# A decoder block on eight cores: its one list of steps is laid out anew, with every step kept

**Trace summary.** One profiled execution on the slowest core, in us unless ns is written; L12 is line 12 of the kernel. 1 busy time (PEld: TensorE's weight loads), 2 busy tenths in 40 slices (PEclk: granted clock), 3 DMA queues, 4 the chain that ended last, 5 costly groups with the idle time before them and its releaser, 6 DMA issues.

```text
span 217.6 us, 3986 instructions; the slowest of 8 cores (216.3 to 217.6 us)
## 1 busy us (share of the span) xinstructions
PE 193.8 (89%) x1336; PEld 149.2 (69%) x1336; DVE 165.8 (76%) x284; ACT 152.1 (70%) x446; POOL 124.7 (57%) x156
## 2 busy tenths in 40 slices
...
DMA packets 7463, 16.62 MB, mean 76 GB/s; under 512 B 866, under 2 KB 4850, under 8 KB 6804
## 3 DMA queue, kind: packets, MB, share of 16 engines
...
## 4 chain that ended last, share of the span: by engine, by line
PE 57%; DVE 13%; ACT 12%; POOL 8%; issue 8%; POOLq 0%; DVEq 0%; ACTq 0%
PE y_ps L843 7%; PE u_ps L822 7%; PE bank L723 5%; PE y_ps L684 4%; POOL weighted L1828 4%; PE y_ps L741 3%; DVE state L1413 3%; PE bank L709 3%; ACT c_rows L1279 2%; ACT decay L1233 2%; PE bank L945 2%; PE bank L750 2%; PE y_ps L971 2%; PE bank L871 2%; DVE d_ps L1413 2%
## 5 line engine op out<-in xcount | busy, mean ns | idle before, releaser
L1828 POOL TENSOR_TENSOR weighted<-state,c_rows 128x512 f32<-128x512 f32 x48 | 61.7, 1299 | 13.1 <-PE y_ps L843 8.8
L1804 POOL TENSOR_TENSOR u_sb<-dtx,b_rows 128x512 f32<-128x512 f32 x32 | 41.0, 1286 | 19.1 <-DVE b_rows L1387 15.0
L1413 DVE TENSOR_TENSOR_SCAN state<-decay,u_ps 128x512 f32<-128x512 f32 x32 | 38.6, 1206 | 6.6 <-POOL weighted L1828 2.3
L1233 ACT ACTIVATE decay<-dt,negA 128x127 f32<-128x127 f32 x128 | 40.4, 388 | 2.9 <-DVE state L1413 2.9
L1233 ACT ACTIVATE d_ps<-dt,negA 128x127 f32<-128x127 f32 x128 | 39.3, 355 | 1.9 <-DVE d_ps L1438 1.8
L843 PE MATMUL y_ps<-ident,weighted 128*128 128x128 f32 x256 | 35.6, 276 | 1.7 <-POOL weighted L1828 1.1
L822 PE MATMUL u_ps<-b_diag,dtxT 128*128 128x256 f32 x128 | 33.5, 388 | 3.0 <-DVE state L1413 2.3
L1842 POOL TENSOR_TENSOR ln_rstd<-ln_var,minus_half 128x1 f32<-128x1 f32 x8 | 4.8, 606 | 52.3 <-DVE ln_var L1499 52.3
L843 PEld LDWEIGHTS y_ps<-ident,weighted 128*128 128x128 f32 x256 | 29.3, 143 | 6.7 <-POOL weighted L1828 2.2
L822 PEld LDWEIGHTS u_ps<-b_diag,dtxT 128*128 128x128 f32 x128 | 22.4, 190 | 6.9 <-DVE state L1413 3.1
L1413 DVE TENSOR_TENSOR_SCAN d_ps<-d_ps,u_sb 128x512 f32<-128x512 f32 x16 | 19.5, 1217 | 1.7 <-ACT d_ps L1233 1.0
...
## 6 DMA issues: line engine op xcount, KB each, us to landing
...
```

The lines of the kernel that those rows point to most:

```text
L1233: a = nc.scalar.activation((decay if on_pe(s) else d_ps)[g // 2 % DECAYS][:, e, n, 1:], dt[v % 2][:, chunk(s) + e, 1:], ACT.Exp, scale=neg ...
L1413: nc.vector.tensor_tensor_scan(into, decays, u, 0.0, ALU.mult, ALU.add).then_inc(scanned, 1)
L1804: nc.gpsimd.tensor_tensor(u_sb[g % 2][:, :, :, :], dtx[v % 2][:, chunk(s):chunk(s) + 2, :].unsqueeze(2).to_broadcast([P, 2, 2, W]), b_rows ...
L1828: nc.gpsimd.tensor_tensor(weighted[g % RING][:, :, :, :], state[:, slot(s), :, :].rearrange("p (e n) l -> p e n l", e=2), c_rows[v % 2][:, ...
```

**Old kernel.**

| | us |
|---|---|
| median of 3 runs (lowest to highest) | 220.43 (219.37 to 220.75) |
| the profiled execution's own time | 219.43 |
| its span on the slowest core (all cores) | 217.6 (216.3 to 217.6) |
| TensorE matmul busy | 193.8 (89%) |
| VectorE busy | 165.8 (76%) |
| ScalarE busy | 152.1 (70%) |
| GpSimd busy | 124.7 (57%) |
| chain that ended last: TensorE, VectorE, ScalarE, GpSimd, issue | 57%, 13%, 12%, 8%, 8% |

**Reference program.**

```python
for i in range(2):                                   # two Mamba layers, sequence 256, model 256, inner 512, state 16
    h = layernorm(x, ln_w[i], ln_b[i])
    xc, z = split(h @ in_w.T); xc = silu(conv4(xc) + cb)
    dt, B, C = split(xc @ xp_w.T); dt = softplus(dt @ dtp_w.T + dtp_b)
    state = scan(exp(dt * A) * state + dt * xc * B)  # per channel and state number, over time
    x = x + ((sum_n(C * state) + xc * D) * silu(z)) @ out_w.T
x = layernorm(x0 + layernorm(x))
x = layernorm(x + attention(x, ctx, mask))           # 16 heads of 16
h = silu(conv3(bit_linear(x, w1)))                   # weights scaled by mean |w|, rounded to -1, 0, 1
x = layernorm(x + bit_linear(h, w2))
```

**Modification.** Only `ORDER` differs. Both lists hold the same 739 steps; the relative order of steps of one engine changes in many places through all four visits, in attention and in the feed-forward part. The largest moves are those of the weight preparation, of `project_z` and `copy_z` of visit 0, and of steps that carry a state from one tile to the next. The diff is cut to the stretches around them.

```diff
 ORDER = [
...
-    ("silus", 0), ("convolve", 0, 1), ("sum_weights", 0), ("project_rows", 0), ("copy_rows", 0), ("project_dt", 0),
-    ("softplus", 0), ("turn_rows", 0), ("project_z", 0), ("b_diagonals", 0), ("unit_decay", 0, 0), ("scale_x", 0),
-    ("turn_dtx", 0), ("copy_z", 0), ("unit_decay", 0, 1), ("mask_off",), ("normalise", 1), ("spread_rows", 0),
-    ("copy_dtxT", 0), ("unit_decay", 0, 2), ("turn_x", 1), ("copy_spread", 0), ("unit_input", 0, 0),
-    ("unit_input", 0, 1), ("copy_hT", 1), ("project_keys",), ("scan", 0, 0), ("unit_input", 0, 3), ("scan", 0, 1),
-    ("project_values",), ("copy_keys",), ("unit_input", 0, 5), ("unit_decay", 0, 3), ("mean_weights", 0), ("skip", 0),
-    ("invert_mean", 0), ("quantise_weights", 0, 0), ("unit_decay", 0, 4), ("project_x", 1, 0), ("project_x", 1, 1),
-    ("copy_values",), ("quantise_weights", 0, 1), ("weigh", 0, 0), ("copy_x", 1, 0), ("unit_input", 0, 2),
...
-    ("copy_probs", 0, 5), ("sum_weights", 1), ("turn_gated", 3), ("scores", 0, 3), ("copy_gated", 3),
...
-    ("copy_probs", 0, 6), ("invert_sums", 0), ("mean_weights", 1), ("norm_f_add", 1), ("copy_probs", 0, 7),
...
-    ("quantise_weights", 1, 0), ("middle_tap", 0, 2), ("spread_recip", 1), ("copy_probs", 1, 7),
-    ("quantise_weights", 1, 1), ("silu_first", 0), ("weigh_values", 1, 1), ("quantise_weights", 1, 2),
-    ("copy_recip_rows", 1), ("middle_tap", 0, 3), ("normalise_o", 1), ("outer_taps", 0, 2), ("project_o", 1),
...
+    ("copy_x", 0, 1), ("silus", 0), ("convolve", 0, 1), ("project_rows", 0), ("copy_rows", 0), ("normalise", 1),
+    ("project_dt", 0), ("softplus", 0), ("scale_x", 0), ("turn_rows", 0), ("spread_rows", 0), ("b_diagonals", 0),
+    ("turn_dtx", 0), ("mask_off",), ("copy_dtxT", 0), ("copy_spread", 0), ("unit_decay", 0, 0), ("project_z", 0),
+    ("unit_input", 0, 1), ("unit_decay", 0, 1), ("unit_input", 0, 3), ("turn_x", 1), ("unit_input", 0, 0),
+    ("unit_decay", 0, 2), ("project_keys",), ("scan", 0, 0), ("unit_decay", 0, 3), ("scan", 0, 1),
+    ("unit_decay", 0, 4), ("project_values",), ("copy_z", 0), ("unit_input", 0, 5), ("sum_weights", 0), ("skip", 0),
...
+    ("unit_input", 0, 4), ("weigh", 0, 2), ("unit_decay", 0, 6), ("mean_weights", 0), ("add_unit", 0, 0),
+    ("scan", 0, 4), ("add_unit", 0, 1), ("weigh", 0, 3), ("copy_x", 1, 1), ("add_unit", 0, 2), ("unit_decay", 0, 7),
...
+    ("unit_decay", 0, 9), ("quantise_weights", 0, 0), ("weigh", 0, 4), ("unit_decay", 0, 10), ("convolve", 1, 1),
+    ("scan", 0, 7), ("silus", 1), ("quantise_weights", 0, 1), ("weigh", 0, 5), ("unit_input", 0, 10),
...
+    ("copy_probs", 0, 1), ("unit_decay", 3, 11), ("sum_weights", 1), ("scores", 0, 1), ("add_carry", 3, 11),
...
+    ("add_unit", 3, 14), ("copy_probs", 0, 5), ("add_unit", 3, 15), ("mean_weights", 1), ("gate", 3), ("scores", 0, 3),
...
+    ("invert_mean", 1), ("quantise_weights", 1, 0), ("project_out", 3), ("exps", 0, 7), ("turn_probs", 0, 6),
...
+    ("copy_recip_rows", 1), ("quantise_weights", 1, 1), ("weigh_values", 1, 1), ("quantise_weights", 1, 2),
+    ("linear_1", 0, 1), ("normalise_o", 1), ("tap_first", 0), ("unscale", 0, 1), ("middle_tap", 0, 2),
...
 ]
```

More of the change, by code:

```diff
@@ L146 @@
-    ("weigh", 2, 4), ("unit_input", 2, 10), ("copy_x", 3, 1), ("unit_decay", 2, 9), ("convolve", 3, 0),
-    ("weigh", 2, 5), ("unit_decay", 2, 10), ("scan", 2, 9), ("weigh", 2, 6), ("add_unit", 2, 4), ("unit_decay", 2, 11),
-    ("scan", 2, 10), ("add_unit", 2, 5), ("unit_input", 2, 11), ("add_unit", 2, 6), ("unit_decay", 2, 12),
-    ("project_z", 3), ("weigh", 2, 9), ("unit_input", 2, 13), ("clear_edge", 2, 9), ("scan", 2, 11),
-    ("unit_decay", 2, 13), ("convolve", 3, 1), ("weigh", 2, 7), ("silus", 3), ("offset_x", 0), ("unit_input", 2, 12),
@@ L156 @@
-    ("scale_x", 3), ("unit_input", 2, 15), ("add_unit", 2, 12), ("add_unit", 2, 13), ("clear_edge", 2, 13),
-    ("copy_spread", 3), ("unit_decay", 2, 15), ("turn_dtx", 3), ("scan", 2, 14), ("carry_over", 3, 1),
-    ("copy_dtxT", 3), ("scan", 2, 15), ("weigh", 2, 14), ("unit_decay", 3, 0), ("unit_input", 3, 0), ("weigh", 2, 15),
-    ("unit_decay", 3, 1), ("unit_input", 3, 1), ("add_unit", 2, 14), ("scan", 3, 0), ("add_unit", 2, 15),
-    ("unit_input", 3, 2), ("unit_decay", 3, 2), ("add_carry", 3, 1), ("unit_input", 3, 3), ("gate", 2),
@@ L161 @@
-    ("clear_edge", 2, 15), ("scan", 3, 1), ("turn_gated", 2), ("add_carry", 3, 3), ("copy_gated", 2), ("scan", 3, 2),
-    ("unit_decay", 3, 3), ("unit_input", 3, 5), ("project_out", 2), ("unit_decay", 3, 4), ("carry_over", 3, 2),
-    ("scan", 3, 3), ("weigh", 3, 0), ("unit_decay", 3, 5), ("add_out", 2), ("skip", 3), ("weigh", 3, 1),
-    ("statistics_f", 0), ("unit_input", 3, 4), ("unit_decay", 3, 6), ("norm_f", 0), ("root_f", 0),
-    ("unit_input", 3, 6), ("add_carry", 3, 5), ("unit_decay", 3, 7), ("norm_f_add", 0), ("weigh", 3, 2),
@@ L166 @@
-    ("statistics_1", 0), ("add_unit", 3, 0), ("scan", 3, 4), ("root_1", 0), ("carry_over", 3, 3), ("scan", 3, 5),
-    ("unit_input", 3, 7), ("unit_decay", 3, 8), ("unit_input", 3, 8), ("norm_1", 0), ("add_unit", 3, 1),
-    ("add_carry", 3, 7), ("weigh", 3, 3), ("turn_q", 0), ("scan", 3, 6), ("add_unit", 3, 2), ("copy_xqT", 0),
-    ("unit_decay", 3, 9), ("project_q", 0), ("scan", 3, 7), ("weigh", 3, 4), ("unit_input", 3, 10), ("copy_q", 0),
-    ("unit_decay", 3, 10), ("scan", 3, 8), ("unit_input", 3, 9), ("scores", 0, 0), ("unit_decay", 3, 11),
@@ L171 @@
-    ("maximum", 0, 0), ("add_unit", 3, 3), ("add_carry", 3, 9), ("add_unit", 3, 4), ("unit_input", 3, 11),
-    ("maximum", 0, 1), ("exps", 0, 0), ("scan", 3, 9), ("unit_input", 3, 12), ("exps", 0, 1), ("add_carry", 3, 11),
-    ("weigh", 3, 5), ("scan", 3, 10), ("turn_probs", 0, 0), ("turn_probs", 0, 1), ("copy_probs", 0, 0),
-    ("weigh", 3, 6), ("scan", 3, 11), ("copy_probs", 0, 1), ("unit_decay", 3, 12), ("scores", 0, 1), ("weigh", 3, 7),
-    ("maximum", 0, 2), ("add_unit", 3, 5), ("maximum", 0, 3), ("weigh", 3, 8), ("exps", 0, 2), ("add_unit", 3, 6),
@@ L176 @@
-    ("add_unit", 3, 7), ("weigh", 3, 9), ("exps", 0, 3), ("unit_input", 3, 14), ("unit_input", 3, 13),
-    ("clear_edge", 3, 9), ("scan", 3, 12), ("unit_decay", 3, 13), ("add_unit", 3, 8), ("add_unit", 3, 9),
-    ("add_carry", 3, 13), ("weigh", 3, 10), ("weigh", 3, 11), ("turn_probs", 0, 2), ("unit_decay", 3, 14),
-    ("turn_probs", 0, 3), ("scan", 3, 13), ("weigh_values", 0, 0), ("weigh", 3, 12), ("copy_probs", 0, 2),
-    ("clear_edge", 3, 11), ("scan", 3, 14), ("copy_probs", 0, 3), ("add_unit", 3, 10), ("unit_decay", 3, 15),
@@ L181 @@
-    ("unit_input", 3, 15), ("scores", 0, 2), ("weigh", 3, 13), ("add_unit", 3, 11), ("maximum", 0, 4),
-    ("add_carry", 3, 15), ("add_unit", 3, 12), ("scan", 3, 15), ("weigh", 3, 14), ("exps", 0, 4), ("add_unit", 3, 13),
-    ("weigh_values", 0, 1), ("maximum", 0, 5), ("add_bias", 0), ("add_unit", 3, 14), ("weigh", 3, 15), ("exps", 0, 5),
-    ("turn_probs", 0, 4), ("add_unit", 3, 15), ("copy_probs", 0, 4), ("turn_probs", 0, 5), ("gate", 3),
-    ("copy_probs", 0, 5), ("sum_weights", 1), ("turn_gated", 3), ("scores", 0, 3), ("copy_gated", 3),
@@ L186 @@
-    ("project_out", 3), ("maximum", 0, 6), ("maximum", 0, 7), ("exps", 0, 6), ("weigh_values", 0, 2), ("add_out", 3),
-    ("exps", 0, 7), ("statistics_f", 1), ("turn_probs", 0, 6), ("norm_f", 1), ("turn_probs", 0, 7), ("root_f", 1),
-    ("copy_probs", 0, 6), ("invert_sums", 0), ("mean_weights", 1), ("norm_f_add", 1), ("copy_probs", 0, 7),
-    ("turn_recip", 0), ("statistics_1", 1), ("copy_recip", 0), ("weigh_values", 0, 3), ("root_1", 1),
-    ("spread_recip", 0), ("norm_1", 1), ("turn_q", 1), ("invert_mean", 1), ("add_bias", 1), ("copy_xqT", 1),
@@ new lines @@
+    ("copy_values",), ("copy_hT", 1), ("unit_input", 0, 2), ("weigh", 0, 0), ("unit_decay", 0, 5), ("project_x", 1, 0),
+    ("scan", 0, 2), ("weigh", 0, 1), ("project_x", 1, 1), ("copy_x", 1, 0), ("scan", 0, 3), ("copy_keys",),
+    ("unit_input", 0, 4), ("weigh", 0, 2), ("unit_decay", 0, 6), ("mean_weights", 0), ("add_unit", 0, 0),
+    ("scan", 0, 4), ("add_unit", 0, 1), ("weigh", 0, 3), ("copy_x", 1, 1), ("add_unit", 0, 2), ("unit_decay", 0, 7),
+    ("scan", 0, 5), ("unit_input", 0, 6), ("unit_input", 0, 7), ("invert_mean", 0), ("unit_decay", 0, 8),
@@ new lines @@
+    ("unit_input", 0, 8), ("scan", 0, 6), ("unit_input", 0, 9), ("negative_A", 1), ("convolve", 1, 0),
+    ("unit_decay", 0, 9), ("quantise_weights", 0, 0), ("weigh", 0, 4), ("unit_decay", 0, 10), ("convolve", 1, 1),
+    ("scan", 0, 7), ("silus", 1), ("quantise_weights", 0, 1), ("weigh", 0, 5), ("unit_input", 0, 10),
+    ("add_unit", 0, 3), ("scan", 0, 8), ("silu_z", 0), ("project_rows", 1), ("scan", 0, 9), ("weigh", 0, 6),
+    ("add_unit", 0, 4), ("quantise_weights", 0, 2), ("copy_rows", 1), ("unit_input", 0, 11), ("project_dt", 1),
@@ new lines @@
+    ("scan", 0, 10), ("add_unit", 0, 5), ("softplus", 1), ("add_unit", 0, 6), ("scale_x", 1), ("weigh", 0, 7),
```

(69 more changed lines are left out.)

82 lines of the change are left out of this document (46 added, 36 removed).

**Outcome.** Change in run time: -1.3%.

| | before | after |
|---|---|---|
| ratio of the times, 95% interval | 1 | 0.987 (0.985 to 0.989) |
| median | 220.43 us (3 runs) | 217.34 us (20 runs) |
| span of core 0 in the profiled execution | 217.6 us | 214.9 us |

The new list is faster by 1.3% by the ratio, and 220.43 times 0.0129 is 2.8 us; the two medians, of 3 and of 20 executions, lie 3.1 us apart. Executions in which TensorE's granted clock fell to 0.81 on some cores for most of the span are left out of the ratios here, unless a line says otherwise. Core 3 was the slowest of the profiled execution of after, with a span of 218.2 us, because a weight transfer came late to it: ScalarE waited 3.58 us for it there and 0.5 us on core 0. All that follows compares core 0 with core 0 unless another is named.

What follows compares the result with a forecast made beforehand. No operation goes away, so time falls only where an engine on the path idled or did work others awaited; TensorE is nearly always busy in the visits. 1 + 1 + 1.3 + 0.5 = 3.8 us off 220.4 gives 216.6 us (212.5 to 220.7).

Steps and rivals of the forecast that it cites:

- the last term, 1.3 us: Between attention and feed-forward: the second weight matrix's first pass, moved into visit 3's project_out, leaves the chain, gaining 1.3 us.
- the inner shuffles: New order inside all four visits: TensorE has little idle time, so at most 1 us gained, half a microsecond counted.
- project_z behind the steps that the first scans need: Start of visit 0: project_z, 1.91 us on TensorE, moves behind the transposes and spread rows, gaining 1 us.
- Two quantising passes leave the third scan's way, a sum comes in: VectorE, visit 0: passes of 2.04 and 2.17 us move later, sum_weights of 2.29 us comes in; 1 us gained.
- The way to slower: VectorE's two weight sums, 2.29 us each, among scans: unabsorbed, with visit gains failing, 223.7 us; slower by over 1%: chance 0.15.

**Why the time fell by 2.8 us, and where the prediction went wrong.**

The main cause: through the four visits TensorE is nearly always busy, and in visit 0 the old list left it idle for 2.89 us between the first scan and the gate that ends the visit, 2.75 us of it in four waits on ScalarE, VectorE and GpSimd. The new list leaves 0.04 us there. Its lead at that gate is 2.86 us, and it is 2.7 us at the end. With the old order up to that gate and the new one behind it the kernel took 1.0008 times the time of before (0.9994 to 1.0021): TensorE's 2.89 us were back, each stage behind was as long as with the new list within 0.3 us, and the gain was gone. So the gain needs the new order of visit 0. That this order is enough by itself is not settled. With it alone, and the old order behind it, two cores at full clock took 214.3 and 215.4 us against a median of 217.0 before; but where TensorE's granted clock was 0.81 of full clock, that kernel took 238.56 us and the whole new list 236.31, so there the rest of the new order gained as well.

The forecast was 216.6 us (212.5 to 220.7), faster; 217.34 us were measured. The direction and the range held, but the sum was 3.8 us where 2.8 came. Two steps failed: the last term, 1.3 us, was worth nothing, and the idle time within the visits was put far too low. That the misses nearly made up for each other is luck.

- *In the visits TensorE is nearly always busy, so the inner shuffles give at most 1 us.* That TensorE sets the pace there was right. The size was not, and this step failed: the busy share was read from 60 to 80 us, nearly all of it in visit 1, which has 0.21 us of idle time, and taken for all four visits. Visit 0 had 2.89 us, and 2.85 us of that went. The term stood at 0.5 us in the sum.
- *project_z behind the steps that the first scans need: 1 us.* This term was too large: 0.34 us came of it, counted from TensorE's last step ahead of both places of project_z to the first scan. TensorE has the same steps to do ahead of that scan in either order, since project_z still stands ahead of the first unit's input; the scan waited 2.55 us for TensorE.
- *Two quantising passes leave the third scan's way, a sum comes in: 1 us.* The passes went behind the seventh scan and later, not the sixth. The third scan did come 3.2 us earlier with the new list, but that is not what sets the time. With the first matrix's preparation alone moved in the old list, that scan came only 1.05 us sooner, counted from the first scan, as it waited 2.56 us for TensorE. TensorE's wait of 0.83 us went, and one of 1.11 us grew to 2.42. A core at full clock took 217.4 us, as before, and the kernel 1.2% more, as four of its eight cores lost clock after the longer wait and took 219.0 to 219.6 us. So the term was worth nothing by itself. Which of the other moves in visit 0 the gain needs was not tried.
- *The first pass of the second matrix is off the chain: 1.3 us.* This step failed. With that pass alone moved the time was 0.9997 of before (0.998 to 1.002): VectorE was free 1.3 us sooner and waited 1.35 us for a copy on ScalarE, as two paths had tied there. And behind that stands TensorE: with the second half of tile 0's linear_1 and its rescaling, which the new list runs late, put back ahead of normalise_o, the taps started 1.7 us earlier, and the tail was 0.3 us shorter, as ScalarE's next silus then waited 1.44 us for TensorE's tap_first. Between the gate of visit 3 and the second tile's normalise_o TensorE was idle for 1.35 us before and 1.97 us after.
- *The way to slower: two sums of 2.29 us among the scans.* With the whole new list no cost of them shows. The first fills time in which the third scan waits for TensorE anyhow, 0.22 us more behind it. The second, at 141.40 us, stands between two scans of visit 3, where TensorE was idle for 2.54 us before and 2.38 us after.

Of the 2.7 us between the two spans, 1.85 us are TensorE's idle time over the whole span (23.83 to 21.98 us), and 0.86 us are busy time (193.77 to 192.91). Since the ends of matmuls are modelled, the second part can't be told from waits inside TensorE's queue.

The Trainium skill, page "Perfetto Trace Analysis", section "Optimization Strategies", says to keep the matmul engine as well utilised as possible and, where it is idle for other engines, to optimise those that block it. The trace agrees: TensorE is idle for 2.85 us less in visit 0, and the span is 2.7 us shorter.
